# Who normalises unit 1, and where two weight pieces are split, in the first two pairs of a self-attention stage

## The chip, the cores and the metric

The kernel runs on the eight cores of one Trainium2 chip, each core on two of the sixteen batch rows, with no traffic between the cores. The metric is device microseconds of the slowest core. Three runs of the kernel before gave 250.22 (median), 249.94 and 251.35 us.

## The reference, cut to what matters

Layer 0 is a self-attention over x (16 heads of 64, two batch rows per core, 256 positions, model width 128), whose projections add a second input u. Layer 1 is two cross-attentions over the same context and an MLP. Only the softmax of layer 0 and the projections that feed it are touched by the change:

```python
h = einsum('od,bdl->bol', Wqkv[i], z[:, :, s:e]) + einsum('od,bdl->bol', Winj[i], u[:, :, s:e])
q, k, v = split(concatenate([h0, h1], axis=2), 3, axis=1)
score = einsum('bndi,bndj->bnij', q + r_w_bias, k) * SCALE
prob = softmax(score, axis=-1)
attn = einsum('bnij,bndj->bndi', prob, v)
x = layernorm(einsum('od,bdl->bol', Wo, attn) + bo + z)
```

## The kernel before

**Pairs and units.** Layer 0 runs in eight pairs p of two heads, called A and B (x = 0 and 1 in the code). A pair has two units, one for each batch row: unit s = 2p + b. A unit's scores fill two PSUM banks, one for each head. VectorE (DVE) takes the row maxima (`maxima0`, L839), ScalarE (ACT) the exponentials and their sums (`exps0`, L602), VectorE the reciprocals (L847) and the product of head A with them (`norm0`, L851, two instructions of 128x256, then the semaphore `normA_done`). GpSimd (POOL) multiplies head B (L481, one instruction of 128x512) once `rec0_done` and `normA_done` are there, and gives `normB_done`. TensorE (PE) transposes head A, then head B (`transposes0`, L1056), VectorE copies the turned A out of PSUM (`pt_a`, L774), ScalarE the turned B (`pt_b`, L560). The scores of the unit two later use the same banks and wait for both copies; the weighted sums (`weighted0`, L1071) wait for them too.

**Weight pieces.** Matmuls run in three passes of rounded parts (L161 to L163), so each weight piece of 128x1024 is split: ScalarE writes the high part (L520), VectorE the low part of the first 448 columns (L739), GpSimd of the other 576 (L444). A projection waits for both low parts (`wait_split`). The piece ("qk", p) holds the q and the k weights of pair p, ("v0", half, c) the value weights, ("wo0",) the output weights of layer 0. The pieces come in a ring of four raw buffers; SyncE (SP) loads the next piece into a buffer when its last one is split.

**The order by hand.** All engines run in program order. `SPLIT_SELF` has for each pair four lists of pieces: early, middle, late and last. `SELF_JOBS` has the projections of each pair: between the scores of the two units, inner (ahead of the transposes) and outer (behind them). In pair 0 the inner projections are two value jobs. In pair 1 they are ("q0", 2) and ("k0", 2), which use piece ("qk", 2), and the outer one is ("k0", 3), which uses piece ("qk", 3); ("q0", 3) follows as the first inner job of pair 2. PE's order in a pair is: scores of unit 2p, between, scores of unit 2p + 1, weighted sums of the pair before, inner, transposes of both units, outer, output product of the pair before.

In the kernel before, pair 0 splits ("qk", 2) as late (ScalarE between the two units' exponentials) and ("wo0",) as last (ScalarE between `pt_b(0)` and `pt_b(1)`, VectorE a pair later behind the maxima). Pair 1 splits ("qk", 3) as middle: ScalarE ahead of the exponentials of unit 2, VectorE between `norm0(2)` and `norm0(3)`, GpSimd ahead of head B of unit 2. ("v0", 1, 0) is the late piece of pair 1.

Of the kernel before, what the change touches and what calls it, by code (L numbers as in the profile page):

```python
# [23 lines left out]
ALU = mybir.AluOpType  # L24
# [5 lines left out]
B = 2  # L30
# [18 lines left out]
SPLIT_AHEAD = [("v0", 0, 0)]  # L49
DVE_ALONE = [("v0", 0, 0), ("v0", 0, 1), ("kv", 1, 6)]  # L50

SPLIT_SELF = [([("v0", 0, 1)], [], [("qk", 2)], [("wo0",)]), ([], [("qk", 3)], [("v0", 1, 0)], []),
              ([], [("qk", 4)], [("v0", 1, 1)], []), ([], [("qk", 5)], [], []), ([], [("qk", 6)], [("qk", 7)], []),
              ([], [], [("kv", 0, 0)], []), ([], [("kv", 0, 1)], [("kv", 0, 2)], []), ([], [("kv", 0, 3)], [], [])]
SPLIT_BRIDGE = [("kv", 0, 4), ("qo", 0, 0), ("kv", 0, 5), ("kv", 0, 6), ("kv", 0, 7)]
# [116 lines left out]
def build(nc, d, out):  # L172
    with ExitStack() as ctx:
# [20 lines left out]
        probs = [[sb(f"p{x}{i}", [P, 2, L]) for i in range(2)] for x in "AB"]  # L194
        probsT = [[sb(f"pT{x}{i}", [P, 2, L]) for i in range(2)] for x in "AB"]
        nmax, sums, rsum = ([sb(f"{n}{x}", [P, 2, 2]) for x in "AB"] for n in ("nmax", "sums", "rsum"))
# [231 lines left out]
        @block.gpsimd  # L428
        def _(pool):
            pool.memset(eps[:], EPS).then_inc(const, 1)  # L430
            pool.memset(mean_w[:], 1.0 / P).then_inc(const, 1)
            pool.memset(ones[:], 1.0).then_inc(const, 1)

            def split(piece):

                if piece in DVE_ALONE:
                    return
                hi, lo = hi_lo(piece)
                cut = slice(columns(piece, lo_dve(piece)), columns(piece))
                if HI_ACT > LO_DVE:  # L440
                    pool.wait_ge(split_hi_act, NUMBER[piece] + 1)
                if HI_ACT < PIECE:
                    pool.wait_ge(split_hi_dve, NUMBER[piece] + 1)
                pool.tensor_tensor(lo[:, cut], raw_of(piece)[:, cut], hi[:, cut].bitcast(F32), ALU.subtract).then_inc(split_lo_pool, 1)  # L444

            def add_bias(n):

                pool.wait_ge(out_bias_in, 16 * B * (n + 1))
                pool.wait_ge(xn_ready, B * (n + 1))

                pool.wait_ge(hT_lo_ready, KT * (n + 1))
                pool.tensor_tensor(flat(X[:]), flat(X[:]), flat(out_bias[:]), ALU.add).then_inc(bias_added, 1)

            def bias_k(ly):

                if ly:
                    pool.wait_ge(s_done, H * ly)
                for b in range(B):
                    pool.tensor_copy(k_sb[:, :, b, P:P + 1], param(ly, BIAS_K).rearrange("p (h o) -> p h o", o=1)).then_inc(bias_k_ready, 1)

            def head_norm(ly, h):

                if (u := unit(ly, h - 1)) is not None:
                    i = u % 3
                    pool.wait_ge(rec_done, u + 1)
                    factor = c_rsum[:, i, :].rearrange("p (b o) -> p b o", o=1).to_broadcast([P, B, P])
                    pool.tensor_tensor(cp[i][:, :, 0:P], cp[i][:, :, 0:P], factor, ALU.mult).then_inc(norm_done, 1)  # L467

            for piece in SPLIT_AHEAD:
                split(piece)  # L470
            for p, (early, middle, late, last) in enumerate(SPLIT_SELF):
                for piece in early + middle:
                    split(piece)
                for b in range(B):
                    s = B * p + b

                    pool.wait_ge(rec0_done, 2 * s + 2)

                    pool.wait_ge(normA_done, s + 1)
                    factor = rsum[1][:, b, :].rearrange("p (i o) -> p i o", o=1).to_broadcast([P, 2, L])  # L480
                    pool.tensor_tensor(probs[1][b][:], probs[1][b][:], factor, ALU.mult).then_inc(normB_done, 1)  # L481
                for piece in late + last:
                    split(piece)
                if p == SHIFT_PAIR - 1:
                    pool.wait_ge(shift_rows_in, 32)
                    pool.tensor_tensor(shift_diff, shift_rows, shift_off, ALU.subtract).then_inc(shift_ready, 1)
                if p == SHIFT_PAIR:
                    bias_k(0)
            for piece in SPLIT_BRIDGE:
                split(piece)  # L490
            add_bias(0)
            for ly in range(LAYERS):
                for h in range(STEPS):
                    for piece in SPLIT_CROSS[ly].get(h, []):
                        split(piece)
                    head_norm(ly, h)
                if ly == 0:
                    bias_k(1)
                    for piece in SPLIT_BETWEEN:
                        split(piece)  # L500
                add_bias(ly + 1)

        @block.scalar
        def _(act):
# [52 lines left out]
            def pt_b(u):  # L557
                act.wait_ge(t0_done, 2 * u + 2)
                wait(act, av0_done, u - 1)
                act.activation(flat(probsT[1][u % 2][:]), pair_bank(u, 1)[:], ACT.Copy).then_inc(ptB_ready, 1)  # L560
# [45 lines left out]
            for p in range(PAIRS):  # L606
                (early, middle, late, last), (between, inner, outer) = SPLIT_SELF[p], SELF_JOBS[p]
                for piece in early + middle:
                    split(piece)
                if p == CONTEXT_PAIR:  # L610
                    act.wait_ge(ctx_in, 16)
                    act.activation(c_hi[:], c_raw[:], ACT.Copy).then_inc(c_hi_ready, 1)
                exps0(2 * p)
                for job in between:
                    evac(job)
                for piece in late if p == 0 else []:
                    split(piece)
                exps0(2 * p + 1)
                evac(inner[0])
                if p:  # L620
                    av_high(p - 1)
                evac(inner[1])
                pt_b(2 * p)
                for piece in late if p else last:
                    split(piece)
                pt_b(2 * p + 1)
                for job in outer:
                    evac(job)
                if p == CONTEXT_PAIR:
                    for ly in range(LAYERS):  # L630
                        ins = act.mul(param(ly, BQ), param(ly, BQ), SCALE)
                    ins.then_inc(bq_ready, 1)
                    act.wait_ge(bq_ready, 1)
# [31 lines left out]
            for ly in range(LAYERS):  # L665
                for h in range(STEPS):
# [5 lines left out]
                    if (u := unit(ly, h - 1)) is not None:  # L672
# [3 lines left out]
                        for b in range(B):  # L676
                            ins = act.activation(cp[u % 3][:, b, :], SB[u % 2][:, 256 * b:256 * b + P + 1], ACT.Exp,  # L677
                                                 bias=c_nmax[:, u % 3, b:b + 1], accum_out=c_sums[:, u % 3, b:b + 1])
# [47 lines left out]
        def _(dve):  # L726
# [115 lines left out]
            def norm0(s):  # L842

                b = s % 2
                for x in range(2):
                    dve.wait_ge(exp0_done, 2 * s + x + 1)
                    dve.reciprocal(rsum[x][:, b, :], sums[x][:, b, :]).then_inc(rec0_done, 1)  # L847
                dve.wait_ge(rec0_done, 2 * s + 1)
                for it in range(2):
                    row = probs[0][b][:, it, :]  # L850
                    ins = dve.tensor_scalar(row, row, rsum[0][:, b, it:it + 1], None, ALU.mult)  # L851
                ins.then_inc(normA_done, 1)

            behind = []
            for p in range(PAIRS):
                (early, middle, late, last), (_, inner, outer) = SPLIT_SELF[p], SELF_JOBS[p]
                maxima0(2 * p)
                if p == 0:
                    evac(AHEAD[2])
                    evac(AHEAD[3])  # L860
                    for piece in early:
                        split(piece)
                maxima0(2 * p + 1)
                for piece in behind:
                    split(piece)
                norm0(2 * p)
                for piece in middle:
                    split(piece)
                if p == CONTEXT_PAIR:
                    dve.wait_ge(c_hi_ready, 1)  # L870
                    dve.tensor_tensor(c_lo[:], c_raw[:], c_hi[:].bitcast(F32), ALU.subtract).then_inc(c_lo_ready, 1)
                norm0(2 * p + 1)
                evac(inner[0])
                if p:
                    av_low(p - 1)
                pt_a(2 * p)
                pt_a(2 * p + 1)
                evac(inner[1])
                for piece in late if p == 0 else []:
                    split(piece)  # L880
                behind = late + last if p else last
                for job in outer:
                    evac(job)

# [455 lines left out]
```

## Time and profile before

| what | value |
|---|---|
| median of three runs | 250.22 us (249.94 to 251.35) |
| the profiled execution: time, span | 250.05 us, 248.1 us (core 5, the slowest; the others 247.0 to 247.7) |
| busy: PE, ACT, DVE, POOL | 240.7, 187.6, 174.2, 99.5 us |
| granted TensorE clock | 0.999 of full speed on core 5 |

Times in rows are microseconds from the span's start. A row of the timeline is start, duration, engine, line, operation, output<-inputs, shapes and count; in square brackets the idle time of the engine ahead of it and what released it. Instructions on one engine overlap a little at their ends, so the next start is some 0.05 to 0.15 us ahead of the end shown.

### The profile page before, as it was taken

To read this page: it belongs to the slowest core of one execution; us is meant where nothing else is said; L and a number is where in the kernel's file an instruction comes from. 1 tells how busy PE (TensorE), PEld (TensorE's weight loads), DVE (VectorE), ACT (ScalarE), POOL (GpSimd) and SP (SyncE) were. 2 spreads that over 40 slices of the span, in tenths; PEclk is the share of its full clock that TensorE was granted. 3 is DMA by queue.
4 is the path that set the end of the run, shared out by engine and by line. 5 is a ranking of instruction groups with operands and counts; after the bars stand their busy time and mean duration, and the time that the engine had idled before them with its cause. 6 is when DMAs were issued, how large, how long until landed. Compare 5 with 4: busy or idle time off the path is not lost.

```text
span 248.1 us, 5659 instructions; the slowest of 8 cores (247.0 to 248.1 us)
## 1 busy us (share of the span) xinstructions
PE 240.7 (97%) x1962; PEld 220.2 (89%) x1962; DVE 174.2 (70%) x378; ACT 187.6 (76%) x489; POOL 99.5 (40%) x107
## 2 busy tenths in 40 slices
PE   8999999999999999999899999999999999998895
PEld 8876887877978878889899999999999999997895
DVE  1268989497779987559576767967946798964641
ACT  3389988686979995657886888965798899965480
POOL 0003764452426555224563345642257456620100
PEclk9999999999999999999999999999999999999999
DMA  6983352327802404524583733553455266400001
GB/s 140 282 253 118 122 179 73 101 87 102 180 15 87 154 18 170 169 89 141 140 212 112 188 139 90 158 187 98 113 172 169 98 209 199 50 4 0 0 3 42
DMA packets 10075, 30.17 MB, mean 122 GB/s; under 512 B 1120, under 2 KB 2880, under 8 KB 10048
## 3 DMA queue, kind: packets, MB, share of 16 engines
q1 hardware_dynamic: 9616, 28.25, 38.9%
q10 hardware_dynamic: 432, 1.57, 3.3%
q8 instruction: 16, 0.26, 0.5%
q14 instruction: 11, 0.09, 0.2%
HBM read 29.54 MB, written 0.28 MB: 120 GB/s over the span
## 4 chain that ended last, share of the span: by engine, by line
PE 80%; DVE 8%; ACT 4%; DMA 4%; issue 2%; SPq 1%; POOL 1%; ACTq 0%; DVEq 0%; POOLq 0%
PE bank L161 16%; PE bank L163 15%; PE bank L162 15%; PE bank L1198 6%; PE bank L1116 5%; PE bank L1056 5%; PE bank L1071 5%; PE bank L1046 4%; DMA raw<-in_w 4%; PE bank L1107 3%; DVE short_lo L739 2%; ACT v_sb L677 1%; PE bank L1247 1%; PE bank L1253 1%; PE bank L1248 1%
## 5 line engine op out<-in xcount | busy, mean ns | idle before, releaser
L444 POOL TENSOR_TENSOR short_lo<-raw,short_hi 128x576 fp32r<-128x576 f32 (+1 forms) x27 | 35.6, 1320 | 39.1 <-ACT short_hi L520 38.9
L481 POOL TENSOR_TENSOR pB<-pB,rsumB 128x512 f32<-128x512 f32 x16 | 18.4, 1153 | 42.3 <-DVE pA L851 21.3
L520 ACT ACTIVATE short_hi<-raw 128x1024 fp32r<-128x1024 f32 x30 | 31.7, 1056 | 1.7 <-DMA raw<-in_w 1.7
L467 POOL TENSOR_TENSOR v_sb<-v_sb,c_rsum 128x256 f32<-128x256 f32 x32 | 19.5, 611 | 31.7 <-DVE c_rsum L823 31.7
L677 ACT ACTIVATE v_sb<-bank,c_nmax 128x129 f32<-128x129 f32 x64 | 23.0, 365 | 8.7 <-DVE c_nmax L932 8.2
L739 DVE TENSOR_TENSOR short_lo<-raw,short_hi 128x448 fp32r<-128x448 f32 (+2 forms) x30 | 25.3, 843 | 3.4 <-ACT short_hi L520 3.4
L444 POOL TENSOR_TENSOR long_lo<-raw,long_hi 128x384 fp32r<-128x384 f32 (+1 forms) x17 | 20.4, 1199 | 10.1 <-ACT long_hi L520 9.9
L161 PE MATMUL bank<-q0h,long_hi 128*128 128x256 f32 x64 | 20.7, 323 | 0.7 <-DVE q0h L807 0.6
L929 DVE COPY v_sb<-bank 128x256 f32<-128x256 f32 x32 | 13.6, 425 | 9.9 <-PE bank L1107 9.0
L1198 PE MATMUL bank<-k_sb,v_sb 128*128 128x129 f32 x128 | 19.9, 277 | 0.1
L547 ACT ACTIVATE k_sb<-bank,small 128x256 f32<-128x256 f32 x32 | 13.4, 471 | 8.3 <-PE bank L163 7.9
L671 ACT ACTIVATE av_hi<-bank,small 128x256 fp32r<-128x256 f32 x32 | 15.2, 476 | 5.8 <-PE bank L1116 4.7
L1116 PE MATMUL bank<-v_sb 128*128 128x128 f32 x128 | 19.5, 274 | 0.1
L161 PE MATMUL bank<-c_lo,short_hi 128*128 128x256 f32 x64 | 19.1, 298 | 0.0
L161 PE MATMUL bank<-long_lo,av_hi 128*128 128x256 f32 x64 | 18.3, 286 | 0.4 <-DVE av_lo L815 0.4
L161 PE MATMUL bank<-short_lo,c_hi 128*128 128x256 f32 x64 | 18.4, 287 | 0.3 <-ACT k_sb L547 0.3
L815 DVE SCALAR_TENSOR_TENSOR av_lo<-bank,small,av_hi 128x256 fp32r<-128x256 f32 x32 | 15.4, 480 | 4.3 <-ACT av_hi L671 3.8
L602 ACT ACTIVATE pA<-bank,nmaxA 128x256 f32<-128x256 f32 x32 | 14.9, 478 | 4.3 <-DVE nmaxA L839 4.2
L520 ACT ACTIVATE long_hi<-raw 128x1024 fp32r<-128x1024 f32 x17 | 18.0, 1060 | 0.0
L162 PE MATMUL bank<-q0h,long_lo 128*128 128x256 f32 x64 | 18.0, 281 | 0.0
L162 PE MATMUL bank<-c_hi,short_lo 128*128 128x256 f32 x64 | 18.0, 281 | 0.0
L163 PE MATMUL bank<-q0h,long_hi 128*128 128x256 f32 x64 | 18.0, 281 | 0.0
(166 smaller groups left out, 861.7 us busy)
## 6 DMA issues: line engine op xcount, KB each, us to landing
raw<-in_w SPq DMA_DIRECT2D x47, 512.0 KB, 4.5
v_sb<-in_w_halves SPq DMA_DIRECT2D x4, 256.0 KB, 7.2
v_sb<-shift_dram ACTq DMA_DIRECT2D x2, 512.0 KB, 5.9
u_raw<-in_out_biases SPq DMA_DIRECT2D x6, 128.0 KB, 9.3
shift<-shift_dram SPq DMA_DIRECT2D x1, 512.0 KB, 7.1
shift<-shift_dram ACTq DMA_DIRECT2D x1, 512.0 KB, 7.8
X<-in_x SPq DMA_DIRECT2D x1, 256.0 KB, 2.8
u_raw<-in_u SPq DMA_DIRECT2D x1, 256.0 KB, 6.2
```

Of the source, the lines that this page charges most:

```text
L161: pe.matmul(out, w_hi, m_lo, start=start, stop=False, skip_group_check=skip)
L162: pe.matmul(out, w_lo, m_hi, start=False, stop=False, skip_group_check=skip)
L163: return pe.matmul(out, w_hi, m_hi, start=False, stop=stop, skip_group_check=skip)
L444: pool.tensor_tensor(lo[:, cut], raw_of(piece)[:, cut], hi[:, cut].bitcast(F32), ALU.subtract).then_inc(split_lo_pool, 1)
L467: pool.tensor_tensor(cp[i][:, :, 0:P], cp[i][:, :, 0:P], factor, ALU.mult).then_inc(norm_done, 1)
L481: pool.tensor_tensor(probs[1][b][:], probs[1][b][:], factor, ALU.mult).then_inc(normB_done, 1)
L520: act.activation(hi[:, cut], raw_of(piece)[:, cut], ACT.Copy).then_inc(split_hi_act, 1)
L677: ins = act.activation(cp[u % 3][:, b, :], SB[u % 2][:, 256 * b:256 * b + P + 1], ACT.Exp, bias=c_nmax[:, u % 3, b:b + 1], accum_out=c_sum ...
L739: dve.tensor_tensor(lo[:, cut], raw_of(piece)[:, cut], hi[:, cut].bitcast(F32), ALU.subtract).then_inc(split_lo_dve, 1)
L815: dve.scalar_tensor_tensor(half_of(av_lo, u), weighted(u), param(ly, BIAS_V, h - 4, 1), half_of(av_hi, u).bitcast(F32), ALU.add, ALU.subtr ...
L1116: ins = pe.matmul(weighted(u)[:, P * b:P * b + P], v_sb[:, b, P * (h - 3):P * (h - 3) + P], cpT[u % 2][:, b, :], start=True, stop=True)
L1198: ins = pe.matmul(SB[u % 2][:, 256 * b:256 * b + P + 1], q_sb[u % 2][:, b, :], k_sb[:, h - 1, b, :], start=True, stop=True)
```

## The change

Of unit 1 (pair 0, second batch row) VectorE normalises both heads: behind head A it waits for `normB_done` of unit 0 and multiplies head B in two instructions of 128x256, and GpSimd leaves unit 1 out. Piece ("qk", 3) goes from the middle of pair 1 to its late list: ScalarE splits it behind the second inner evacuation and ahead of `pt_b(2)`, VectorE behind its second inner evacuation, GpSimd behind head B of units 2 and 3. ScalarE splits ("wo0",) behind `pt_b(1)`, where before it stood between the two copies; VectorE and GpSimd keep its place. The order of the loads is the same.

```diff
-SPLIT_SELF = [([("v0", 0, 1)], [], [("qk", 2)], [("wo0",)]), ([], [("qk", 3)], [("v0", 1, 0)], []),
+SPLIT_SELF = [([("v0", 0, 1)], [], [("qk", 2)], [("wo0",)]), ([], [], [("qk", 3), ("v0", 1, 0)], []),
...
@@ GpSimd
-                for b in range(B):
+                for b in range(B if p else 1):
                     s = B * p + b
@@ ScalarE
                 evac(inner[1])
+                if p == 1:
+                    split(late[0])
                 pt_b(2 * p)
-                for piece in late if p else last:
+                for piece in (late[1:] if p == 1 else late) if p else []:
                     split(piece)
                 pt_b(2 * p + 1)
+                for piece in [] if p else last:
+                    split(piece)
                 for job in outer:
                     evac(job)
@@ VectorE, norm0
-                dve.wait_ge(rec0_done, 2 * s + 1)
-                for it in range(2):
-                    row = probs[0][b][:, it, :]
-                    ins = dve.tensor_scalar(row, row, rsum[0][:, b, it:it + 1], None, ALU.mult)
-                ins.then_inc(normA_done, 1)
+                for x, done in [(0, normA_done), (1, normB_done)] if s == 1 else [(0, normA_done)]:
+                    dve.wait_ge(rec0_done, 2 * s + x + 1)
+                    if x:
+                        dve.wait_ge(normB_done, s)
+                    for it in range(2):
+                        row = probs[x][b][:, it, :]
+                        ins = dve.tensor_scalar(row, row, rsum[x][:, b, it:it + 1], None, ALU.mult)
+                    ins.then_inc(done, 1)
@@ VectorE, the pairs
                 evac(inner[1])
-                for piece in late if p == 0 else []:
+                for piece in late[0:1] if p <= 1 else []:
                     split(piece)
-                behind = late + last if p else last
+                behind = (late[1:] if p == 1 else late) + last if p else last
                 for job in outer:
                     evac(job)
```

## Rows read from the trace of the kernel before

**Rows 1.** The page's busy times, then the waits of PE: total us, times, longest.
```profile
PE 240.7 (97%) x1962; PEld 220.2 (89%) x1962; DVE 174.2 (70%) x378; ACT 187.6 (76%) x489; POOL 99.5 (40%) x107
...
PE bank L1088 <- DVE pTA L791: 0.7, 1, 0.7
PE bank L161 <- DVE q0h L807: 0.6, 1, 0.6
PE bank L1056 <- POOL pB L481: 0.5, 1, 0.5
...
PE bank L161 <- DVE av_lo L815: 0.4, 1, 0.4
PE bank L161 <- ACT k_sb L547: 0.3, 1, 0.3
```

**Rows 2.** Busy time by stretch: length, PE, PEld, DVE, ACT, POOL, granted clock, DMA.
```profile
34.00:60.00 26.00, 26.00 (x221) 21.62 (x221) 19.39 (x43) 20.41 (x52) 11.23 (x12) 1.00 0.37 92
60.00:117.00 57.00, 56.98 (x479) 48.64 (x475) 45.11 (x99) 44.37 (x115) 23.72 (x19) 1.00 0.38 108
```

**Rows 3.** Timeline of PE, pairs 0 and 1.
```profile
24.81 0.66 PE L1056 MATMUL bank<-small,pB 128*128 128x128 f32 x4 [0.50 <-POOL pB L481]
25.40 0.39 PE L1046 MATMUL bank<-k0l,q0h 64*128 64x256 f32 x2
...
31.89 0.29 PE L163 MATMUL bank<-u_hi,short_hi 128*128 128x256 f32 x1
...
33.55 0.66 PE L1056 MATMUL bank<-small,pB 128*128 128x128 f32 x4
33.96 0.36 PE L161 MATMUL bank<-z_lo,short_hi 128*128 128x256 f32 x1
```

**Rows 4.** Timeline of POOL, the same stretch.
```profile
22.12 1.04 POOL L481 TENSOR_TENSOR pB<-pB,rsumB 128x512 f32<-128x512 f32 x1 [21.01 <-DVE rsumA L847]
23.72 1.04 POOL L481 TENSOR_TENSOR pB<-pB,rsumB 128x512 f32<-128x512 f32 x1 [0.56 <-DVE pA L851]
24.72 1.42 POOL L444 TENSOR_TENSOR short_lo<-raw,short_hi 128x576 fp32r<-128x576 f32 x1
26.09 1.80 POOL L444 TENSOR_TENSOR long_lo<-raw,long_hi 128x576 fp32r<-128x576 f32 x1
...
37.30 1.42 POOL L444 TENSOR_TENSOR short_lo<-raw,short_hi 128x576 fp32r<-128x576 f32 x1 [0.76 <-ACT short_hi L520]
```

**Rows 5.** Timeline of DVE; the second row from a stretch with one of two.
```profile
21.36 0.62 DVE L851 TENSOR_SCALAR pA<-pA,rsumA 128x256 f32<-128x256 f32 x2
...
22.73 0.58 DVE L851 TENSOR_SCALAR pA<-pA,rsumA 128x256 f32<-128x256 f32 x1
...
23.50 0.68 DVE L774 COPY pTA<-bank 128x512 f32<-128x512 f32 x1
...
24.96 1.66 DVE L739 TENSOR_TENSOR short_lo<-raw,short_hi 128x448 fp32r<-128x448 f32 x1
...
34.69 0.68 DVE L753 SCALAR_TENSOR_TENSOR k0l<-bank,k0h 128x512 fp32r<-128x512 f32 x1
```

**Rows 6.** Timeline of ACT, pairs 0 to 3.
```profile
25.51 0.60 ACT L560 ACTIVATE pTB<-bank 128x512 f32<-128x512 f32 x1
...
32.22 0.60 ACT L536 ACTIVATE k0h<-bank 128x512 fp32r<-128x512 f32 x1
...
35.68 0.60 ACT L536 ACTIVATE k0h<-bank 128x512 fp32r<-128x512 f32 x1 [0.56 <-PE bank L163]
36.17 1.05 ACT L520 ACTIVATE short_hi<-raw 128x1024 fp32r<-128x1024 f32 x1
...
48.13 1.05 ACT L520 ACTIVATE short_hi<-raw 128x1024 fp32r<-128x1024 f32 x1
```

**Rows 7.** Timeline of PE, the opening.
```profile
1.17 4.88 PE L1095 MATMUL bank<-mean_w,ones 128*128 128x128 f32 x24 [1.17 <-POOL ones L432]
...
6.75 1.28 PE L1095 MATMUL bank<-mean_w,ones 128*128 128x128 f32 x10
```

## The prediction

> **What bounds the kernel now.** I read four views, in this order. The page's busy times say that TensorE (PE) works for 240.7 of 248.1 us, far ahead of the next engine. The waits of PE say where the little that is left goes: five waits of 0.3 to 0.7 us, one of them in the stretch that the change touches [rows 1]. The table by stretch says that from 34 us to 117 us PE has no idle time at all: 26.00 of 26.00 us and 56.98 of 57.00 us [rows 2]. So a delay of PE at 34 us is carried, and so is a gain. The last view is the timeline of all engines from 22 to 37 us, from which the sum is made [rows 3 to 6].
>
> In that timeline the wait in question is PE's 0.50 us ahead of 24.81 us: the transposes of head B of unit 1 wait for GpSimd (POOL), which multiplies that head from 23.72 us to 24.76 us [rows 3, 4]. Next to it the reader is to see a conflict of VectorE (DVE) with POOL. A product of 128x256 on DVE is worth 0.27 us in a row of two (0.62 for the pair, 0.35 for one). The one that starts at 22.73 us takes 0.58 us and ends at 23.31, 0.15 us behind POOL's 23.16 [rows 4, 5]. So it stood still until POOL was done. The low part on DVE at 24.96 us, 1.66 us long, ends at 26.62, 0.49 us behind POOL's instruction of 24.72 us; POOL's next one, which was ready, then ran till 27.89, 1.80 us where 1.42 is usual [rows 4, 5]. So the engine that stands waiting is served when the other's instruction ends, even when a second one follows at once.
>
> **Unit 1 on VectorE.** The change takes 1.04 us from POOL, at 23.72 us, and adds two products to DVE: 2 x 0.27 = 0.54 us behind head A. The new wait for head B of unit 0 is met: POOL ends that at 23.16 us, while DVE is still at head A. Queued behind it on DVE are the copies of the turned A, on which the scores of unit 2 wait. But POOL, that used to wait 0.56 us for head A of unit 1, now goes from 23.16 us straight to its part of ("qk", 2), whose high part is long written. That is one instruction of 1.42 us, and from here there are two ends, as no row of before shows DVE with several such products in a row while POOL stands waiting.
>
> *If the port goes back and forth:* the first product of head A ends at 23.31 as before; POOL's part then has the port and ends 1.28 us later (27.89 - 26.62 in the like case), at 24.59. The second product ends 0.15 us behind it, 24.74 (23.58 before), and the two of head B at 25.28. PE starts 0.05 us later (24.76 to 24.81 in the rows) at 25.33, 0.52 us later than before. The copy of A (0.68 us, starting some 0.08 us ahead of the end shown) ends at 25.88, so the scores of unit 2 start at 25.93 in place of 25.40: **+0.53 us**. POOL has only this one instruction ready, so it can't be worse than that.
>
> *If DVE keeps the port for its four products:* head B is done at 23.58 + 0.54 = 24.12, PE goes at 24.17, the copy ends at 24.72, and the scores start at 24.77: **-0.63 us**.
>
> I take the first, as the rows' one case with both engines queued was served in turn. The Trainium skill, page "SBUF — State Buffer", section "Who interferes with whom", has a rule for this: the pair of ports that VectorE and GpSimd share is a lock, held for one whole instruction by whoever issued first, while the other blocks. By that rule too POOL, issued at 23.1 us, comes ahead of the second product; the trace agrees for the first (0.58 us where 0.35 is usual).
>
> **Output weights behind both copies.** ScalarE's high part of ("wo0",), 1.05 us, goes behind `pt_b(1)`, which stood at 25.51 us only because PE's transposes ended then [rows 6]. The copy comes as soon as the transposes end, as before; the high part ends later, by 27.6 us, and POOL's low part by 29.1. VectorE takes its part behind the maxima, at about 29.4 (four of 0.60 us behind 27.0), and the first output product comes behind ("k0", 3). So this costs nothing; what hides it is the 6 us until that product. As a by-product DVE's part of ("qk", 2) no longer meets POOL: 24.96 to 26.62 us becomes about 26.4 to 27.0, and the maxima of unit 2 come 0.4 us later, less than the scores do [rows 5].
>
> **Piece ("qk", 3).** Here I find the price. The outer projection of pair 1, ("k0", 3), needs this piece, and its first matmul was at 33.96 us [rows 3]. Before, the piece was split ahead of unit 3's head A, and PE did not wait for it. Now ScalarE starts on it only behind the evacuation of ("k0", 2), whose last matmul ends at 32.18 us (31.89 + 0.29), with the evacuation at 32.22 [rows 3, 6]. One pair later the trace has the same three steps in a row for another qk piece: evacuation at 35.68, high part at 36.17 for 1.05 us, POOL's low part at 37.30 for 1.42 us, ending at 38.72 [rows 4, 6]. That is 3.04 us from the start of the evacuation to the end of the low part. DVE's own low part is asked for after the low part of k0, 34.69 us and 0.68 long in the kernel before [rows 5]; POOL's instruction is already running, so DVE ends 0.48 us behind it. POOL's head B of unit 3 is no hindrance: it ends some 0.9 us before the high part.
>
> So the piece is ready 0.04 + 3.04 + 0.48 + 0.05 = 3.61 us after the last matmul of ("k0", 2), while the transposes between fill 33.96 - 32.18 = 1.78 us, in which there is a small wait for head B of unit 3 already. Nothing stands in PE's order to fill the rest: the output product and the scores of pair 2 are behind the projection. With the scores shifted by +0.53 us: 32.18 + 0.53 + 3.61 = 36.32, **2.36 us** behind 33.96. With -0.63: 35.16, **1.20 us** behind.
>
> The shift of ("k0", 3) is all, since any earlier gain or loss in pairs 0 and 1 is inside it. `pt_b(2)` stands behind the high part on ScalarE, about 2.2 us later than before, and ("v0", 1, 0) behind that, but the scores that wait for the copy and the projection of pair 2 that needs the piece come behind ("k0", 3). SP's load that waits for the buffer of ("qk", 3), that of ("qk", 5), goes out at 36.3 us; ScalarE splits that piece at 48.13 us in the kernel before [rows 6], which leaves nearly 12 us for one load while the DMA is busy to 0.37 [rows 2]. From 34 us on PE is full [rows 2], so I carry the shift whole.
>
> **The sum.** 250.05 us of the profiled execution (248.1 us span and 1.95 around it) + 2.36 = **252.4 us**. That execution is 0.17 us below the median of the runs, which is inside their scatter.
>
> **The rivals.**
>
> *DVE keeps the port.* Then the same wait for ("qk", 3) costs only +1.20: 251.25 us. For it: DVE starts each product before the last has ended (0.27 us apart, 0.35 long), so the port may never be let go. Against it: the low part on DVE that was let in between two of POOL's instructions.
>
> *Not slower: later waits give it back.* PE's four other waits, of 0.7, 0.6, 0.4 and 0.3 us [rows 1], come after 117 us. If what ends them does not move with PE, they shrink: 2.36 - 2.0 leaves 250.4 us. This decides from the point at which the releasers (the normalised rows, the low parts, the k evacuation) are fed by loads and not by PE. Against it: all of them are made from PE's own results.
>
> *The wait for ("qk", 3) does not show.* It would take a piece ready by 33.7 us, when the transposes without a wait end; then only the 0.50 us and the small wait at 33.55 are saved, 249.4 us. Three steps of 3.04 us in 1.5 us speak against it; so does the code, where PE has to wait.
>
> *PE falls to the lower clock in its pause.* PE stands still for some 2.0 us, longer than any pause in the rows. The granted clock is 1.00, the level of 2.4 GHz, in every stretch that I read, pauses of 0.7 us included [rows 1, 2]. In the opening 24 short matmuls took 4.88 us, 0.203 each, and later 10 took 1.28, 0.128 each [rows 7]; if such an opening came again, 24 x 0.075 = 1.8 us would be added: 254.2 us. The Trainium skill, page "TensorE: Matmul & The Clock Gate", section "Part 1: The HAM clock gate", says that the throttled clock is the default and that activity releases it; no run here shows a fall in mid-kernel.
>
> **How the numbers follow.** The port in turn 0.65, DVE keeping it 0.20, given back later 0.04, wait not showing 0.05, lower clock 0.06. A difference of 0.5%, 1.25 us, is about what a measurement of this kernel can tell from no change. The first and the last are slower by more; 251.25 us lies just at that bound, so I halve it; given back counts as the same. That makes slower 0.81, same 0.14, faster 0.05. The range goes from 251.25 less 0.35 us of scatter to 252.4 plus the 0.5 us of one more blocked instruction and 0.5 us of scatter: 250.9 to 253.4. It leaves out the lower clock and the two cases without a loss, 0.15.
>
> **What would show it.** Right: PE idle for about 2 us at the first matmul of ("k0", 3), released by the low part on DVE (L739), and no other new wait of PE. A second product of head A on DVE of over 1 us, ending just behind POOL's low part, would show the port in turn; four products of 0.35 us the rival. Head B of unit 1 on DVE, POOL with 15 head-B products in place of 16. Wrong: no idle time of PE between 30 and 40 us, a chain in which ("qk", 3) is split before the transposes end, or PE's later waits shrunk by as much as was lost.

## The result, and the profile after

| kernel | median, us | ratio to the kernel before | 95% interval |
|---|---|---|---|
| before (with these runs) | 250.34 | 1 | |
| changed | 253.59 (253.45 to 253.96) | 1.0126 | 1.0094 to 1.0158 |

The change costs 3.25 us. The forecast was 252.4 us with a range to 253.4, so the side was right, but the time lies 0.2 us outside the range and the loss is 1.4 times the one forecast (3.25 against 2.35). In three of the five sets of runs below the chip granted only 13/16 of the clock (0.81) for long stretches, whatever the kernel, so the times of those sets decide nothing, and only what does not hang on that clock is used.

The waits of TensorE (PE) in the changed kernel, on core 2: total us, times, longest. There is one new wait of 1.9 us, and the 0.5 us for GpSimd (POOL) [rows 1] has become 0.9 us for VectorE (DVE). The waits of 0.7, 0.6, 0.4 and 0.3 us are as before, so nothing was given back there.

```profile
PE bank L161 <- DVE short_lo L743: 1.9, 1, 1.9
...
PE bank L1063 <- DVE pA L858: 0.9, 1, 0.9
PE bank L1095 <- DVE pTA L795: 0.7, 1, 0.7
PE bank L161 <- DVE q0h L811: 0.6, 1, 0.6
PE bank L161 <- DVE av_lo L819: 0.4, 1, 0.4
PE bank L161 <- ACT k_sb L547: 0.3, 1, 0.3
```

The timelines of core 0, the slowest, answer to [rows 3 to 6]. The opening differs from core to core, so I count from the start of POOL's first product: 21.97 us here, 22.12 in [rows 4]. PE:

```profile
24.62 0.66 PE L1063 MATMUL bank<-small,pA 128*128 128x128 f32 x4 [0.90 <-DVE pA L858]
25.15 0.66 PE L1063 MATMUL bank<-small,pB 128*128 128x128 f32 x4
25.95 0.39 PE L1053 MATMUL bank<-k0l,q0h 64*128 64x256 f32 x2
...
33.74 0.60 PE L1063 MATMUL bank<-small,pB 128*128 128x128 f32 x4
36.20 0.39 PE L161 MATMUL bank<-z_lo,short_hi 128*128 128x256 f32 x1 [1.86 <-DVE short_lo L743]
```

POOL, then DVE:

```profile
21.97 1.04 POOL L481 TENSOR_TENSOR pB<-pB,rsumB 128x512 f32<-128x512 f32 x1 [20.85 <-DVE rsumA L851]
22.97 1.45 POOL L444 TENSOR_TENSOR short_lo<-raw,short_hi 128x576 fp32r<-128x576 f32 x1
...
34.25 3.16 POOL L444 TENSOR_TENSOR short_lo<-raw,short_hi 128x576 fp32r<-128x576 f32 x2 [0.79 <-ACT short_hi L520]
```

```profile
22.57 2.00 DVE L858 TENSOR_SCALAR pA<-pA,rsumA 128x256 f32<-128x256 f32 x2
24.49 0.60 DVE L858 TENSOR_SCALAR pB<-pB,rsumB 128x256 f32<-128x256 f32 x2
25.02 1.28 DVE L778 COPY pTA<-bank 128x512 f32<-128x512 f32 x2
26.21 0.61 DVE L743 TENSOR_TENSOR short_lo<-raw,short_hi 128x448 fp32r<-128x448 f32 x1
...
34.66 0.67 DVE L757 SCALAR_TENSOR_TENSOR k0l<-bank,k0h 128x512 fp32r<-128x512 f32 x1
35.25 0.89 DVE L743 TENSOR_TENSOR short_lo<-raw,short_hi 128x448 fp32r<-128x448 f32 x1
```

And ACT, from the evacuation of ("k0", 2) on:

```profile
32.63 0.60 ACT L536 ACTIVATE k0h<-bank 128x512 fp32r<-128x512 f32 x1
33.13 1.05 ACT L520 ACTIVATE short_hi<-raw 128x1024 fp32r<-128x1024 f32 x1
```

The pair of head A of unit 1 takes 2.00 us; in the kernel before it took 0.85 (23.58 - 22.73), as its first product stood behind POOL there too, and a pair alone takes 0.62 [rows 5]. POOL's part of ("qk", 2), from 22.97 us, has slipped in between the two. The scores of unit 2 start 25.95 - 21.97 = 3.98 us from the mark (3.28 before), and ("k0", 3) at 36.20 - 21.97 = 14.23 us (33.96 - 22.12 = 11.84 before). That is 2.39 us later: 0.56 us at the evacuation (32.63 - 21.97 = 10.66 us, 32.22 - 22.12 = 10.10 before), and the rest in the chain behind it, high part, POOL's and DVE's low parts, 36.20 - 32.63 = 3.57 us (33.96 - 32.22 = 1.74 from the evacuation to ("k0", 3) before). DVE comes to its low part only at 35.25 us, behind two copies and the low part of k0; there it stands behind POOL and takes 0.89 us, where 0.61 is usual (26.21 us).

The rest is in the clock. The mean granted clock by core:

```profile
core 0: 251.8 us, clock 0.993
...
core 2: 250.2 us, clock 1.000
core 3: 251.6 us, clock 0.993
core 4: 250.5 us, clock 1.000
```

Six of the eight cores read 0.993. Two stretches behind the pause on core 0, where the clock fell, and then the same on core 2, where it did not: length, PE busy and matmuls, PEld, DVE, ACT, POOL, granted clock.

```profile
37.10:40.40 3.30, 3.30 (x16) 2.55 (x16) 0.69 (x1) 1.54 (x2) 1.01 (x3) 0.50 0.50 159
40.40:60.00 19.60, 19.60 (x165) 16.07 (x162) 15.43 (x36) 15.52 (x45) 8.93 (x9) 1.00 0.27 91
```

```profile
37.10:40.40 3.30, 3.30 (x37) 2.68 (x38) 1.63 (x3) 1.76 (x3) 1.58 (x3) 1.00 0.42 159
40.40:60.00 19.60, 19.60 (x156) 16.27 (x153) 15.52 (x36) 16.01 (x46) 8.29 (x9) 1.00 0.37 112
```

PE reads as wholly busy in both, but at half the clock, 1.2 GHz, it starts 16 matmuls where the other core starts 37. From the mark to the end it is 250.2 - 21.9 = 228.3 us on the two cores without the fall, 229.7 to 230.1 on the six with it, and 225.9 to 226.1 in the kernel before. So the pause costs 2.3 us and the fall another 1.5. The two profiled executions differ by 253.68 - 250.05 = 3.63 us, the medians by 3.25; that this is less than the sum is probably because the slowest core is also picked by its opening (the mark lies at 21.3 to 22.2 us).

### The profile page after: what moved, and what is told of

The parts are those of the page before. It is cut to its first block, busy times and chain, and to the rows that moved or that the text cites. A ratio compares the mean times of both kernels' runs of the same rounds, so it can differ in the third digit from the quotient of the medians.

```text
span 251.8 us, 5660 instructions; the slowest of 8 cores (250.2 to 251.8 us)
## 1 busy us (share of the span) xinstructions
PE 242.2 (96%) x1962; PEld 221.8 (88%) x1962; DVE 175.2 (70%) x380; ACT 187.4 (74%) x489; POOL 98.1 (39%) x106
## 4 chain that ended last, share of the span: by engine, by line
PE 81%; DVE 7%; ACT 5%; DMA 4%; issue 2%; SPq 1%; POOL 0%; ACTq 0%; DVEq 0%
PE bank L161 16%; PE bank L163 15%; PE bank L162 15%; PE bank L1078 6%; PE bank L1205 5%; PE bank L1123 5%; PE bank L1063 5%; PE bank L1053 5%; DMA raw<-in_w 4%; PE bank L1114 3%; DVE short_lo L743 1%; ACT v_sb L681 1%; PE bank L1254 1%; PE bank L1260 1%; PE bank L1255 1%
## 5 line engine op out<-in xcount | busy, mean ns | idle before, releaser
L481 POOL TENSOR_TENSOR pB<-pB,rsumB 128x512 f32<-128x512 f32 x15 | 17.2, 1144 | 43.1 <-DVE rsumA L851 22.8
```

## The experiments

**The fall of the clock: the pause filled.** The changed kernel again, and the same with eight matmuls in PE's pause whose result nobody needs; nothing is left out.

```diff
+                if p == 1:
+                    for _ in range(8):
+                        pe.matmul(OUT[:, 0:P], ones[:], mean_w[:], start=True, stop=True)
                 for job in outer:
                     project(job)
```

> The changed kernel once more, as the partner of the kernel with the filled pause on the same chip. Theory: the pause of 1.86 us ahead of ("k0", 3) on all cores; a fall to half the clock for 3.4 us behind it on most cores; cores with the fall some 1.4 to 1.6 us longer than cores without one at the same clock otherwise; 253.6 us at full clock.

> The changed kernel with its pause filled by eight idle matmuls, next to the changed kernel on the same chip. Theory: no core falls to half the clock, ("k0", 3) starts at the same time, and the time is 1.2 to 1.6 us below the changed kernel's in the same state (252.3 us at full clock). Rival (the fall costs nothing, or the filling only moves it): the same time as the changed kernel.

Measured side by side: the changed kernel 254.35 us, 1.0146 (1.0113 to 1.0179) of the kernel before; filled 253.08 us, 1.0099 (1.0064 to 1.0134). Core 2 of the changed kernel, then of the filled one, same columns as above:

```profile
33.00:36.20 3.20, 1.34 (x13) 1.10 (x11) 3.07 (x5) 3.02 (x5) 2.40 (x3) 1.00 0.11 44
36.20:40.40 4.20, 4.20 (x27) 3.46 (x29) 0.69 (x1) 1.54 (x2) 2.49 (x3) 0.68 0.35 129
```

```profile
33.00:36.20 3.20, 3.12 (x28) 2.92 (x27) 2.66 (x5) 2.60 (x4) 2.44 (x2) 1.00 0.03 8
36.20:40.40 4.20, 4.20 (x46) 3.43 (x46) 2.04 (x4) 2.16 (x5) 2.49 (x3) 1.00 0.40 125
```

PE is busy ahead of 36.2 us in the second, the clock stays, and ("k0", 3) is 14.23 to 14.29 us from the mark as without the filling. From the mark to the end all eight cores need 228.3 to 228.6 us; in the changed kernel beside it 228.3 to 228.4 (four cores without a fall) and 229.7 to 229.9 (four with). So idle work in the pause is worth 1.27 us in the medians and 1.45 on a core. With four runs each the times touch (253.78 us the fastest of the changed kernel, 253.91 the slowest of the filled one); the lengths from the mark do not, and by them the theory holds and its rival falls. What is left of the loss, 253.08 - 250.70 (the kernel before, beside it) = 2.38 us, agrees with the 2.36 us that were forecast for the late piece. Three earlier runs of the filled kernel (below) showed no fall to half on any core either. Over all profiles of kernels with the pause, 28 of 56 cores fell; of the 104 in those without it, none.

Of the executions without a profile the record has the mean clock of each core, and there the pause is not the only way: at full clock otherwise, three cores of kernels without it read 0.993 too, two in one run of the kernel before (253.06 us) and one in a run of the swapped pieces (252.13 us). No trace shows where their clock fell.

**("qk", 3) moved alone.** On the kernel before, in `SPLIT_SELF`:

```diff
-([], [("qk", 3)], [("v0", 1, 0)], [])
+([], [], [("qk", 3), ("v0", 1, 0)], [])
```

with the split calls of ScalarE (ACT) and DVE moved as in the change.

> The kernel before with ("qk", 3) moved alone. Theory: a pause of 1.86 us, ("k0", 3) 13.67 us behind GpSimd's first product at full clock, and behind it a fall to half the clock on some cores, which costs those 1.45 us: 251.9 us plus the fall, 253.3 us. Rival (at full clock the piece is in time): 250.2 us.

Measured: 252.82 us, 1.0086 (1.0061 to 1.0110), 0.5 us below the 253.3 expected; ("k0", 3) at 35.07 - 21.41 = 13.66 us from the mark, three of eight cores with a fall. PE on core 4:

```profile
35.07 0.39 PE L161 MATMUL bank<-z_lo,short_hi 128*128 128x256 f32 x1 [1.86 <-DVE short_lo L741]
```

Spans from the mark are 227.8 to 228.0 us without the fall, 229.3 to 229.4 with it. The wait is 1.8 us of the loss by itself and brings the fall along. Three earlier runs (below) had the same pause.

**Unit 1 and the output weights, with ("qk", 3) back.** The changed kernel with the piece in the middle of pair 1, in all four places as before. The first expectation, and that of the run at full clock:

> The changed kernel with ("qk", 3) split in the middle of pair 1 again; unit 1 on VectorE and the output weights behind both copies stay. Theory (the pause of TensorE ahead of ("k0", 3) comes from the moved piece alone; unit 1 on VectorE costs about 0.5 us through the port): no pause ahead of ("k0", 3), no fall of the clock, the second product of head A of unit 1 still near 1.5 us, and ("k0", 3) some 0.6 us later than in the kernel before, as ScalarE has two high parts ahead of the exponentials of unit 2: 250.7 to 251.0 us. Rival (unit 1 on VectorE causes the pause and the fall): 253 us or more.

> The changed kernel with ("qk", 3) split in the middle of pair 1 again. Theory: the wait for head A of unit 1 of 0.9 us, no pause of over 1 us, no fall of the clock, ("k0", 3) 13.1 us behind GpSimd's first product (1.2 later than before), 251.3 us at full clock. Rival (unit 1 on VectorE causes most of the loss): 252.5 us or more.

Measured: 1.0048 (1.0006 to 1.0089) over three runs, so some 251.4 us; no fall in any of the four profiles of this kernel. ("k0", 3) starts 13.00 us from the mark, 1.16 later than before, not the 0.6 first expected. The first exponential of unit 2 on ACT in the kernel before, then ACT here, where the mark is 21.56 us:

```profile
27.25 0.47 ACT L602 ACTIVATE pA<-bank,nmaxA 128x256 f32<-128x256 f32 x1 [0.20 <-DVE nmaxA L839]
```

```profile
25.93 1.05 ACT L520 ACTIVATE long_hi<-raw 128x1024 fp32r<-128x1024 f32 x1
26.88 1.05 ACT L520 ACTIVATE short_hi<-raw 128x1024 fp32r<-128x1024 f32 x1
27.82 0.47 ACT L602 ACTIVATE pA<-bank,nmaxA 128x256 f32<-128x256 f32 x1
```

Both high parts stand ahead of the exponentials of unit 2, which start 27.82 - 21.56 = 6.26 us from the mark in place of 27.25 - 22.12 = 5.13. DVE is as late by itself. Its low part of the output weights, before and here:

```profile
28.93 0.81 DVE L739 TENSOR_TENSOR long_lo<-raw,long_hi 128x448 fp32r<-128x448 f32 x1
```

```profile
28.93 1.40 DVE L741 TENSOR_TENSOR long_lo<-raw,long_hi 128x448 fp32r<-128x448 f32 x1
```

Counted from the mark it starts 0.56 us later (7.37 us, 6.81 before), behind the later scores and maxima, and it takes 0.59 us more, as it stands behind POOL's low part of ("qk", 3), which runs from 28.44 to 29.86 us. The two engines meet at the last reciprocal of unit 3: it starts at 31.61 us, 0.04 us behind ACT's last sum, while DVE was busy until then. From there the lateness runs through POOL to PE, which waits 0.5 us for head B of unit 3. I had counted this for ACT, but not the output weights' low part on DVE behind POOL's two.

**POOL holds back.** One wait more in the changed kernel, for POOL:

```diff
+                if p == 0:
+                    pool.wait_ge(normB_done, 2)
                 for piece in late + last:
                     split(piece)
```

> The changed kernel with one wait more: GpSimd starts its part of ("qk", 2) only when VectorE is done with head B of unit 1. Theory (VectorE's product stood behind that part): all four products of unit 1 near 0.35 us but the first (0.58), the scores of unit 2 about 1.2 us earlier than in the changed kernel, ("k0", 3) 1.2 us earlier too (1.2 us later than in the kernel before), with the same pause and the same fall of the clock: 252.7 us. Rival (VectorE is slowed by something else): products and time as in the changed kernel, 253.6 us.

Six of the cores had 13/16 of the clock for a stretch ahead of the pause; two kept the full clock up to it. DVE on one of them, core 6, mark at 22.39 us:

```profile
23.00 0.84 DVE L860 TENSOR_SCALAR pA<-pA,rsumA 128x256 f32<-128x256 f32 x2
23.76 0.60 DVE L860 TENSOR_SCALAR pB<-pB,rsumB 128x256 f32<-128x256 f32 x2
24.29 1.28 DVE L780 COPY pTA<-bank 128x512 f32<-128x512 f32 x2
```

The pair takes 0.84 us in place of 2.00, as in the kernel before (0.85), and ("k0", 3) starts 13.09 us from the mark, 1.14 earlier than in the changed kernel, with the pause still 1.86 us and the fall behind it on both. So POOL's part was all that DVE newly stood behind.

**Both repairs, and what takes the gain.** The changed kernel with POOL's wait and ("qk", 3) back in the middle:

> The changed kernel with GpSimd holding its part of ("qk", 2) until head B of unit 1 is done, and with ("qk", 3) split in the middle of pair 1 again. Theory: the scores of unit 2 come 0.6 us earlier than in the kernel before, but ScalarE has the high parts of ("wo0",) and ("qk", 3) ahead of the exponentials of unit 2, which start as before, 5.1 us behind GpSimd's first product; so ("k0", 3) starts at 11.8 to 12.0 us behind it as before: 250.1 to 250.3 us, no gain. Rival (the earlier scores are carried to the end): ("k0", 3) at 11.2 us, 249.4 us.

Measured: 0.998 (0.994 to 1.002), ("k0", 3) 11.83 to 11.86 us from the mark: no gain. The scores of unit 2 are 0.45 us earlier than before (24.56 - 21.73 = 2.83 us), but ACT, mark at 21.73 us, starts the exponentials 26.84 - 21.73 = 5.11 us from it, as before, behind two high parts:

```profile
24.95 1.05 ACT L522 ACTIVATE long_hi<-raw 128x1024 fp32r<-128x1024 f32 x1
25.90 1.05 ACT L522 ACTIVATE short_hi<-raw 128x1024 fp32r<-128x1024 f32 x1
26.84 0.47 ACT L604 ACTIVATE pA<-bank,nmaxA 128x256 f32<-128x256 f32 x1
```

DVE is held up here too, behind POOL's low part of ("qk", 3), which runs from 27.45 to 28.87 us:

```profile
28.00 1.35 DVE L743 TENSOR_TENSOR long_lo<-raw,long_hi 128x448 fp32r<-128x448 f32 x1
```

Which of the two engines alone would take the gain was not tried.

**The two pieces in each other's place.** The changed kernel with POOL's wait, with ("qk", 3) as the last piece of pair 0 and ("wo0",) late in pair 1. As the output weights come later, the first output product goes behind the scores of unit 5:

```diff
-[("qk", 2)], [("wo0",)]), ([], [], [("qk", 3), ("v0", 1, 0)], [])
+[("qk", 2)], [("qk", 3)]), ([], [], [("wo0",), ("v0", 1, 0)], [])
...
                 scores0(2 * p + 1)
+                if p == 2:
+                    out_product0(0)
...
-                if p:
+                if p > 1:
                     out_product0(p - 1)
```

> GpSimd holding its part of ("qk", 2), ("qk", 3) and ("wo0",) in each other's place, the first output product behind the scores of unit 5. Theory: at full clock ("k0", 3) 11.0 us behind GpSimd's first product and 249.2 to 249.5 us; in any case 0.2 to 1.0 us below the kernel before at the same granted clock. Rival: no difference from the kernel before.

Measured: 249.79 us, 0.9975 (0.9946 to 1.0004), 0.91 us below the median of the kernel before beside it but 0.3 above the 249.2 to 249.5 expected; by its time alone the rival of no difference still stands. The trace is sharper: ("k0", 3) 10.97 to 11.06 us from the mark, 225.1 to 225.4 us from the mark to the end (225.9 to 226.1 before). ACT, mark at 22.05 us, has one high part ahead of the exponentials and waits for the maxima, and DVE's low part behind the maxima takes 0.61 us:

```profile
25.28 1.05 ACT L522 ACTIVATE short_hi<-raw 128x1024 fp32r<-128x1024 f32 x1
26.64 0.48 ACT L604 ACTIVATE pA<-bank,nmaxA 128x256 f32<-128x256 f32 x1 [0.32 <-DVE nmaxA L845]
```

Unit 1 on DVE alone, and the output weights behind both copies alone, each on the kernel before, were not tried.

**The same kernels at 13/16 of the clock.** Ten more runs with the edits above, from the three sets that came first. The filled pause:

> The changed kernel with eight matmuls of 128x128 more on TensorE ahead of ("k0", 3), on data and into a bank that nobody needs then; their result is overwritten. Theory (the loss is 2.3 us of waiting and 1.6 us of lower clock that follows the pause): ("k0", 3) starts as late as in the changed kernel, but the clock stays at 1.00 on all cores and the time is 252.3 us. Rival (the clock has nothing to do with the pause, or costs nothing): 253.6 us as in the changed kernel.

> The changed kernel with eight matmuls of 128x128 more on TensorE ahead of ("k0", 3), as in the run of this kernel on a chip with a lower granted clock, now on another. Theory: ("k0", 3) starts 14.2 us behind GpSimd's first product as in the changed kernel, the clock stays at 1.00 on all cores, and the time is 252.3 us (1.2 to 1.3 less than the changed kernel). Rival (the fall of the clock costs nothing): 253.6 us.

> The changed kernel with eight matmuls of 128x128 more on TensorE ahead of ("k0", 3), a third time, as the two chips before granted 13/16 of the clock for long stretches in every kernel. Theory: no fall to half the clock on any core, ("k0", 3) 14.2 us behind GpSimd's first product, 252.3 us at full clock otherwise. Rival (the fall of the clock costs nothing): 253.6 us.

In all three no core fell to half the clock; 13/16 of it moved ("k0", 3) to between 14.23 and 14.84 us from the mark. The moved piece alone:

> The kernel before with ("qk", 3) moved alone. Theory: the scores of unit 2 come as before, TensorE stands still for about 1.8 to 1.9 us ahead of ("k0", 3), which starts 1.83 us later than before (3.61 us behind the last matmul of ("k0", 2) in place of 1.78), and the clock falls on most cores, which adds 1.6 us on those: 253.5 us, and spans 1.6 us shorter on cores without a fall. Rival (the moved piece costs only its wait): 252.0 us and no fall.

> The kernel before with ("qk", 3) moved alone, on another chip. Theory: a pause of 1.86 us ahead of ("k0", 3), which starts 13.67 us behind GpSimd's first product, with a fall of the clock on several cores: 253.3 us, and 251.9 us on cores without one. Rival (without the later scores the piece is in time): 250.2 us.

> The kernel before with ("qk", 3) moved alone, a third time. Theory: a pause of 1.86 us (as in both runs so far), ("k0", 3) 13.67 us behind GpSimd's first product at full clock, a fall to half the clock on several cores: 253.3 us, and 251.9 us on cores without one. Rival (at full clock the piece is in time): 250.2 us.

The pause was 1.85 to 1.86 us on every core, and three, two and three cores fell. ("qk", 3) back in the middle, after the first run quoted above:

> The changed kernel with ("qk", 3) split in the middle of pair 1 again, on another chip. Theory: no pause of TensorE of over 1 us, no fall of the clock, the wait for head A of unit 1 of 0.9 us stays, ("k0", 3) some 12.4 us behind GpSimd's first product (11.84 before, 14.23 in the changed kernel): 250.7 us. Rival (unit 1 on VectorE causes most of the loss): 252.5 us or more.

> The changed kernel with ("qk", 3) split in the middle of pair 1 again, a third time. The two runs so far showed no long pause and no fall to half the clock, but ("k0", 3) 13.1 us behind GpSimd's first product under 13/16 of the clock, later than the 12.4 expected. Theory: at full clock a loss of 0.6 to 1.3 us against the kernel before, 250.9 to 251.6 us. Rival (unit 1 on VectorE causes most of the loss): 252.5 us or more.

No pause of over 1 us behind the mark and no fall, but ("k0", 3) at 13.0 to 13.1 us on every core in place of the 12.4 expected, and of 13.00 at full clock: a slower PE moves it by 0.1 us at most, so ACT, DVE and POOL set it. The two pieces in each other's place:

> The changed kernel with GpSimd holding its part of ("qk", 2) until head B of unit 1 is done, with ("qk", 3) as the last piece of pair 0 and ("wo0",) as the first late piece of pair 1 (the two change places), and with the first output product behind the scores of unit 5. Theory (the port and the late piece are all that the change loses; without them its gain shows): no pause of TensorE, ("k0", 3) 0.85 us earlier than in the kernel before, 11.0 us behind GpSimd's first product: 249.2 to 249.5 us. Rival (another engine of pair 1, ScalarE above all, takes the gain): 250.0 to 250.5 us.

> GpSimd holding its part of ("qk", 2), ("qk", 3) and ("wo0",) in each other's place, the first output product behind the scores of unit 5, a second time. Theory: no pause, ("k0", 3) 11.0 us behind GpSimd's first product, 249.2 to 249.5 us. Rival (ScalarE takes the gain in pair 1): 250.0 to 250.5 us.

No pause and no fall; the times lay 0.79 and 0.50 us below the kernel before beside them.

## Why the prediction missed

- **The port in turn: right in kind, the size a little short.** Head B of unit 1 was to be transposed 0.52 us later; it starts 25.15 - 21.97 = 3.18 us from the mark against 2.69, so 0.49. The scores came 0.70 us later against 0.53 forecast, as PE took 0.80 us from the start of those transposes to the scores (0.59 before); at the evacuation of ("k0", 2) 0.56 of it was left. By the rule of the Trainium skill's page "SBUF — State Buffer", section "Who interferes with whom" (whoever issued first holds the shared ports for its whole instruction), POOL had to come ahead of the second product; the trace agrees, as that product took 1.50 us.
- **("qk", 3): right.** 2.36 us later was forecast, 2.39 measured; the chain behind the evacuation was 3.57 us in both, from durations that the trace had one pair later.
- **All carried: nearly.** Some 0.1 us of the 2.39 was given back (2.3 at the end on cores without a fall). That the output weights cost nothing holds only with ("qk", 3) gone from its old place: together they hold up ACT by a whole high part, and DVE's low part by 0.6 us.
- **The lower clock: here it failed.** It stood among the rivals at 0.06 and outside the range. Its size was near (1.8 us forecast, 1.45 to 1.5 measured), which is in part luck, as it was taken from the number of slow matmuls in the opening, and the fall came behind the pause and not in it. Its chance was not near. The step at fault is the reading of the granted clock, 1.00, through pauses of up to 0.7 us, as evidence for a pause of some 2 us. The trace had nothing on so long a pause behind the opening. And nothing in the chance counts the cores: the time is that of the slowest of eight, so the fall of a few is enough. With the fall in the forecast the sum would have been 250.05 + 2.36 + 1.5 = 253.9 us.
- **The waits of PE: misread in part.** The view of the kernel before has seven, not five: 1.2 us ahead of the first matmul and 0.5 us at 15.99 us, both in the opening, come on top. The sum does not use them.
- The rivals in which DVE keeps the port, the wait does not show, or later waits give it back fell with the rows above.

## What to carry to other kernels

A weight piece is late when the chain of its preparation (here evacuation, high part, low part on two engines, 3.6 us) starts behind the last thing that the consumer does before it needs it; the chain can be added up from any other piece in the same trace. Work taken from one of two engines that share a port lets the other run ahead into the first one's way; one wait more on it was worth 1.1 us here at ("k0", 3). And a pause of TensorE can have a second price, in lower clock behind it: in the profiles here no core fell behind pauses of up to 0.9 us, nor of up to 1.4 us on single cores in the opening, while behind those of 1.86 us half of them did, and in a kernel on eight cores the unluckiest one counts.

## What was not expected of the hardware

Behind the same pause of 1.86 us, with the same instructions, some cores fell to 1.2 GHz and others did not: six of eight in one execution, four and three in two others. Where it fell in these three, the lower clock began 0.5 to 1.6 us behind the end of the pause, with PE busy again; on core 0 it held through the stretch 37.1 to 40.4 us. Eight idle matmuls, 1.8 us of work that nobody needs (3.12 less 1.34 us busy), kept it at 2.4 GHz on all eight. The Trainium skill, page "TensorE: Matmul & The Clock Gate", section "Part 1: The HAM clock gate", calls the throttled clock the default that activity releases; the falls here agree, at 0.50 in the granted clock, and the filled pause agrees too.
